# One 64-row buffer for both sides of the exponents' product, constant rows written once, convolution results in place, and a new order of steps in a Mamba-2 and ternary-FFN kernel

## Chip, cores and metric

The kernel runs on the 8 cores of one Trainium2 chip, each core on 2 of the 16 sequences, with the weights repeated on every core. No core talks to another. The metric is the device time of the slowest core in microseconds.

## What is computed

The reference, cut to what matters (16 sequences of 512 tokens, 256 features; 8 heads of 64; state size 128; all float32):

```
h = layernorm(x)
z, xBC, dt = split(h @ in_proj_w.T)               # 512, 512+128+128, 8
xBC = silu(conv4(xBC) * conv_w + conv_b)          # causal, 4 taps, per channel
xs, B, C = split(xBC)
dt = softplus(dt + dt_bias);  dA = exp(dt * -exp(A_log))
S_t = dA_t * S_{t-1} + (dt_t * xs_t) B_t          # per head, along the sequence
y_t = S_t C_t + D * xs_t
y = rms_norm(y * silu(z)) * norm_w
x = x + layernorm(h + y @ out_proj_w.T)
f = gelu(layernorm(x) @ ternary(W1).T + b1) @ ternary(W2).T + b2
x = x + layernorm(f)
```

## The kernel before

A core's 1024 tokens are 8 tiles of 128 (`t` = 0..7, four per sequence). Five engines run five hand-made instruction streams that meet only at semaphores. One list, `ORDER`, holds some 526 pairs (step name, number); each engine walks it and issues the steps it owns, so `ORDER` fixes the order of every engine's queue: a step that waits holds back all that stands behind it on its engine.

The steps in short. `ln1`, `u`, `uT`, `uT hi`, `uT lo`: first layer norm, transposition and a split of each operand into a high fp32r part and the low rest (products are sums of high and low products). `w hi`, `w lo`, `wout scale`, `wout hi`, `wout lo`: the same for the weights, on ACT and POOL. `conv in` q (PE): input product of channel tile q of 12 (6 per sequence) into one of four PSUM banks; the first three numbers are early halves, `conv in` i is q = i - 3 from there on. `tap0` and `tap1` (ACT) scale the bank for two of the four taps; `taps` i (DVE) adds the remaining taps for q = 2i and 2i+1; `add tap1` (POOL) adds the second tap for q < 10; `silu` q (ACT) ends the channel. `tap0` writes a ring of six `acc` buffers, `tap1` writes into `xbc`, and `silu` goes from `acc` to `xbc`.

The scan is done in chunks: for tile t a 128 x 128 matrix of decays for each head is exp of a difference of running sums. `softplus` 0 to 14 (DVE, with `softplus exp` on ACT) makes dt; `dt floor`, `step decay`, `sums`, `log dt`, `log dt rows` (POOL, into `lnd4`), `sum exps`, `head sums` make the running sums as rows in PSUM. `split sums` b (DVE) turns a half of these into high and low rows: for each group of two tiles 32 rows into `c_lhs` and 32 rows into `c_rhs`, whose other 32 rows are constant ones (set by POOL at the start). `diff lhs` g (ACT) multiplies `c_lhs` by a 0/1 column that selects a tile and writes 64 rows of `dlhs`; `diff rhs` (POOL) multiplies `c_rhs` by a column that selects a head and writes 64 rows of `drhs`. `diff` (PE) multiplies the two (rows 64 and up hold the causal mask, from `mask` on POOL) and `decay` (ACT) takes exp into `R`. `B and G`, `B G copy`, `mask G` prepare B and the product of B and C; `mix` (DVE) multiplies `R` by it; `x token`, `x state`, `skip` prepare x; `intra`, `state`, `inter`, `inter decay`, `scale state`, `new state`, `add inter`, `y` form the output and carry the state S.

Then `gate`, `gateT`, `gate hi`, `gate lo`, `gate square`, `gate mean`, `gate pow`, `project`, `attn out`, `attn stats`, `attn pow`, `x1`, `ln2 ...`, `u2`, `u2T ...`, and for pairs of tiles `up`, `gelu`, `hidden hi`, `hidden lo`, `down`, `ffn ...`, `residual`, `store`. `abs sum`, `abs sums`, `w1`, `w2` (DVE) make the weights ternary, `b2` (DVE) splits the second bias.

ACT holds one table of functions at a time; `use(table)` loads another where a step needs it (softplus, log and decay; silu; gelu).

Of the kernel before, what the change touches and what calls it, by code (L numbers as in the profile page):

```python
# [14 lines left out]
CONSTS = 13  # L15
# [31 lines left out]
    ("z", 0), ("wout hi", 0), ("softplus", 0), ("softplus", 1), ("softplus exp", 0), ("wout lo", 0), ("conv in", 9),  # L47
    ("softplus", 2), ("softplus", 3), ("softplus", 4), ("softplus", 5), ("z silu", 0), ("softplus", 6),
    ("softplus", 7), ("tap0", 5), ("softplus", 8), ("z", 1), ("add tap1", 2), ("softplus", 9), ("silu", 0),
    ("softplus", 10), ("softplus", 11), ("silu", 1), ("softplus", 12), ("softplus", 13), ("b2", 0), ("z silu", 1),  # L50
    ("softplus", 14), ("z", 2), ("dt floor", 0), ("step decay", 0), ("taps", 2), ("log dt", 0), ("tap0", 6),
    ("sums", 0), ("log dt rows", 0), ("sum exps", 0), ("chunk decay", 0), ("head sums", 0), ("add tap1", 3),
    ("conv in", 10), ("split sums", 0), ("z silu", 2), ("add tap1", 4), ("tap1", 6), ("z", 3), ("silu", 2),
    ("add tap1", 5), ("dt decay", 0), ("tap1", 7), ("silu", 3), ("head sums", 1), ("diff rhs", 0), ("z silu", 3),
    ("split sums", 1), ("xT", 0), ("diff lhs", 0), ("z", 4), ("diff rhs", 1), ("x token", 0), ("tap0", 7),
# [4 lines left out]
    ("x state", 1), ("new state", 0), ("abs sum", 1), ("taps", 4), ("skip", 1), ("inter", 1), ("diff rhs", 2),  # L60
    ("diff", 3), ("decay", 3), ("abs sums", 1), ("diff rhs", 3), ("diff lhs", 1), ("inter decay", 1), ("diff", 4),
    ("tap0", 10), ("w2", 0), ("B and G", 1), ("intra", 0), ("decay", 4), ("B G copy", 1), ("mask G", 1), ("xT", 2),
    ("B and G", 2), ("conv in", 14), ("z silu", 5), ("x token", 2), ("B G copy", 2), ("z", 6), ("scale state", 1),
    ("tap0", 11), ("mask G", 2), ("y", 0), ("silu", 6), ("add tap1", 7), ("state", 1), ("gate", 0), ("z silu", 6),
    ("diff lhs", 2), ("mix", 1), ("xT", 3), ("x state", 2), ("silu", 7), ("z", 7), ("new state", 1), ("taps", 5),
    ("add inter", 1), ("diff", 5), ("B and G", 3), ("decay", 5), ("x token", 3), ("diff", 6), ("add tap1", 8),
    ("B G copy", 3), ("gateT", 0), ("decay", 6), ("gate hi", 0), ("diff", 7), ("add tap1", 9), ("intra", 1),
    ("decay", 7), ("gate lo", 0), ("diff rhs", 4), ("inter", 2), ("y", 1), ("state", 2), ("silu", 8), ("skip", 2),
    ("gate", 1), ("z silu", 7), ("mix", 2), ("gateT", 1), ("mask G", 3), ("gate square", 0), ("project", 0),
    ("silu", 9), ("scale state", 2), ("skip", 3), ("gate hi", 1), ("inter decay", 2), ("silu", 10), ("intra", 2),  # L70
    ("silu", 11), ("gate lo", 1), ("add inter", 2), ("gate square", 1), ("new state", 2), ("B and G", 4), ("xT", 4),
    ("mix", 3), ("B G copy", 4), ("diff", 8), ("x token", 4), ("mask G", 4), ("inter", 3), ("gate mean", 0),
# [1490 lines left out]
```

## Time and profile before

| | us |
|---|---|
| median of 3 runs (lowest, highest) | 142.37 (141.85, 144.13) |
| profiled execution, its own time | 143.29 |
| its span, first to last instruction, slowest core | 141.6 |
| spans of all cores | 138.5 to 141.6 |
| busy: PE, DVE, ACT, POOL | 122.2, 117.4, 108.0, 95.2 |

The spans are measured inside one execution; 1.7 us lie around the slowest core's span. Busy times are sums over the whole span and hide that different stretches have different limits, so the rows below are mostly by stretch and by instruction. Core 3 is the slowest core, and is meant where no core is named.

### The profile page before, as it was taken

Reading aid. Unit: us, or ns where it says so; the run is one execution under the profiler, and the core shown is the slowest. Engines: PE = TensorE matmul, PEld = TensorE weight load, DVE = VectorE, ACT = ScalarE, POOL = GpSimd, SP = SyncE. Lnnn points to the kernel's source line nnn. Section 1 sums busy time; section 2 is a strip of 40 time slices with the busy share of each in tenths; the row PEclk is TensorE's granted clock in tenths of the full one; section 3 lists DMA queues with packets and bytes.
Section 4 is the critical chain, followed back from the end, with each engine's and each line's share of the span. In section 5 each row is a group of like instructions: output and inputs, shape, how many; then the busy total and the mean of one; then the engine's idle time right before and its main releaser. Section 6 shows DMA issues by size and latency. Waiting matters only on the chain.

```text
span 141.6 us, 2970 instructions; the slowest of 8 cores (138.5 to 141.6 us)
## 1 busy us (share of the span) xinstructions
PE 122.2 (86%) x937; PEld 100.4 (71%) x937; DVE 117.4 (83%) x258; ACT 108.0 (76%) x209; POOL 95.2 (67%) x125
## 2 busy tenths in 40 slices
PE   0327999887999989989898999999999999999970
PEld 0126986664787647755877578769899999999970
DVE  0566876879879999999999999999889979366983
ACT  3063499999998999899978375588767778898471
...
DMA packets 3571, 6.27 MB, mean 44 GB/s; under 512 B 610, under 2 KB 2788, under 8 KB 3300
## 3 DMA queue, kind: packets, MB, share of 16 engines
...
HBM read 5.03 MB, written 1.05 MB: 43 GB/s over the span
## 4 chain that ended last, share of the span: by engine, by line
DVE 32%; PE 27%; issue 12%; ACT 11%; POOL 8%; DMA 4%; DVEq 2%; SPq 1%; POOLq 0%; ACTq 0%
DVE acc L782 6%; DMA X<-x 4%; PE pC L1471 4%; DVE R L904 3%; PE pZ L1449 3%; PE pT L1273 3%; PE pC L1310 3%; PE pE L1379 2%; PE pZ L1345 2%; DVEq L728 2%; DVE w_t L870 2%; DVE uTl L997 2%; DVE wx_f L896 2%; DVE pZ L960 2%; POOL rs L552 2%
## 5 line engine op out<-in xcount | busy, mean ns | idle before, releaser
L782 DVE SCALAR_TENSOR_TENSOR acc<-pC,colp,acc 128x510 f32<-128x510 f32 (+2 forms) x24 | 16.4, 739 | 1.1 <-ACT acc L1104 1.0
L1252 ACT ACTIVATE w_f<-pC,colp 128x256 f32<-128x256 f32 x32 | 13.4, 472 | 4.5 <-PE pC L1471 3.1
L1471 PE MATMUL pC<-wz_hi,w_t 128*128 128x256 f32 x64 | 16.6, 295 | 0.1
L1471 PE MATMUL pC<-wz_lo,w_t 128*128 128x256 f32 x64 | 15.8, 283 | 0.0
L1310 PE MATMUL pC<-uTh,wx_hi 128*128 128x512 f32 (+1 forms) x28 | 11.8, 425 | 2.9 <-DVE uTl L765 2.9
L1057 ACT ACT_TABLE_LOAD x10 | 12.8, 1283 | 1.0 <-PEq L1556 0.8
L616 POOL TENSOR_TENSOR acc<-acc,xbc 128x511 f32<-128x511 f32 x10 | 13.1, 1328 | 0.1
L1471 PEld LDWEIGHTS pC<-wz_hi,w_t 128*128 128x128 f32 x64 | 12.2, 191 | 1.3 <-DVE wz_lo L984 0.9
L1471 PEld LDWEIGHTS pC<-wz_lo,w_t 128*128 128x128 f32 x64 | 12.3, 191 | 0.2 <-issue 0.2
L1170 ACT ACTIVATE R<-pE 128x512 f32<-128x512 f32 x16 | 9.6, 600 | 3.2 <-PE pE L1379 3.1
L904 DVE SCALAR_TENSOR_TENSOR R<-R,bg 128x1024 f32<-128x1024 f32 x8 | 11.4, 1427 | 0.0
L675 POOL TENSOR_TENSOR wx_f<-wx_f 128x512 f32<-128x512 f32 x6 | 8.9, 1486 | 2.7 <-DVE wx_f L896 2.4
L1310 PE MATMUL pC<-uTl,wx_hi 128*128 128x512 f32 (+1 forms) x28 | 10.7, 384 | 0.0
L701 POOL TENSOR_TENSOR uTl<-w_f,uTh 128x512 fp32r<-128x512 f32 x6 | 7.8, 1292 | 3.6 <-ACT uTh L1261 3.6
L1423 PEld LDWEIGHTS pY<-xtok,R 128*64 128x64 f32 x256 | 8.1, 138 | 2.9 <-DVE R L904 2.1
L1510 PE MATMUL pC<-w_t,uTh 128*128 128x256 f32 x40 | 10.0, 287 | 0.0
L1510 PE MATMUL pC<-w_t,uTl 128*128 128x256 f32 x40 | 9.7, 279 | 0.0
L1273 PE MATMUL pT<-ident,u 128*128 128x128 f32 x16 | 4.1, 360 | 6.5 <-DVE u L748 5.5
L1449 PE MATMUL pZ<-wout_hi,wx_hi 128*128 128x256 f32 x32 | 9.7, 302 | 0.0
L1379 PE MATMUL pE<-drhs,dlhs 128*128 128x512 f32 x16 | 7.9, 494 | 2.0 <-ACT R L1170 1.5
L997 DVE TENSOR_TENSOR uTl<-w_f,uTh 128x512 fp32r<-128x512 f32 x10 | 7.2, 718 | 2.9 <-ACT uTh L1261 2.7
L1423 PE MATMUL pY<-xtok,R 128*64 128x64 f32 x256 | 9.2, 225 | 0.4 <-DVE R L904 0.4
...
## 6 DMA issues: line engine op xcount, KB each, us to landing
...
```

The lines of the kernel that those rows point to most:

```text
L616: nc.gpsimd.tensor_tensor(acc[q % RING][:, 1:L], acc[q % RING][:, 1:L], xbc[q // CH][:, q % CH, 1:L], ALU.add).then_inc(tap1_added, 1)
L782: nc.vector.scalar_tensor_tensor(acc[q % RING][:, tap:L], conv_bank(q)[:, 0:L - tap], colp[:, w:w + 1], acc[q % RING][:, tap:L], ALU.mult, ...
L904: nc.vector.scalar_tensor_tensor(Rt, Rt, F32_MAX, bg[t % J][:, 1, :].unsqueeze(1).to_broadcast([P, NH, P]), ALU.min, ALU.mult).then_inc(mi ...
L997: nc.vector.tensor_tensor(hl[:, 2 * q:2 * q + 2, :], hf[q % 2][:], hh[:, 2 * q:2 * q + 2, :].bitcast(F32), ALU.subtract).then_inc(hl_ready ...
L1057: nc.scalar.preload_act_table_set(table)
L1252: nc.scalar.activation(hf[q % 2][:, c, :], pF[q % 2][:, c * HALF:(c + 1) * HALF], ACT.Gelu, bias=colp[:, m:m + 1]).then_inc(gelu_ready, 1)
L1310: nc.tensor.matmul(conv_bank(q)[:, half], wx_hi[:, m, c, :], part[:, c, cols], start=first, stop=False)
L1379: nc.tensor.matmul(pE[:], dlhs[:, t % TB, :], rhs.rearrange("p h t -> p (h t)"), start=True, stop=True).then_inc(diff_ps, 1)
L1423: last = nc.tensor.matmul(pY[half, cols], R[:, t % TB, h, half], xtok[t % XTOKS][:, cols], start=True, stop=True)
L1449: last = nc.tensor.matmul(pP[:, j * DM:(j + 1) * DM], part[t % J][:, c, :], w[:, c, :], start=(c, k) == (0, 0), stop=(c, k) == (KI - 1, 2))
L1471: last = nc.tensor.matmul(pF[q % 2][:, c2 * HALF:(c2 + 1) * HALF], w1_t[:, c, m * P:(m + 1) * P], part[n % 2][:, c, :], start=(c, k) == (0 ...
L1510: last = nc.tensor.matmul(f_out(n, j), part[:, c, j * P:(j + 1) * P], w2_t[:, c, :], start=False, stop=(c, j) in last_of_bank and part is hl)
```

## The change

Five things change together.

1. `c_lhs` and `c_rhs` become one buffer `csum` of 64 rows for each group: `split sums` writes all 64 rows with one instruction for each group of two tiles, 4 in all, not 8. The two blocks of constant rows of `dlhs` and `drhs` no longer are recomputed: a new DVE step `select` writes them once, 64 x 1024 and 64 x 512 elements, and `diff lhs` and `diff rhs` write 32 rows each.
2. `log dt rows` is one copy instead of four instructions, and its zero rows are set at the start. Two memsets of 64 x 512 go.
3. The taps are accumulated in `xbc` itself; only `tap1` has a ring (`tap1_of`), so `tap0` no longer waits for the ring and `tap1` waits for an `add tap1`.
4. The state of the second sequence's first tile is copied out of PSUM by ACT (`first state` 1), not by DVE (`new state` 4).
5. `ORDER` is another one: 527 pairs, the same steps but for `select` and `first state`.

```diff
-        acc = [sb(f"acc{i}", [P, L]) for i in range(RING)]
+        tap1_of = [sb(f"tap1_{i}", [P, L]) for i in range(RING)]
-        c_lhs = sb("c_lhs", [HALF_ROWS, GROUPS, P], F32R)
-        c_rhs = sb("c_rhs", [HALF_ROWS, GROUPS, P], F32R)
+        csum = sb("csum", [HALF_ROWS, GROUPS, P], F32R)
...
-            nc.gpsimd.memset(c_lhs[:].bitcast(F32), 1.0).then_inc(consts, 1)
-            nc.gpsimd.memset(c_rhs[:].bitcast(F32), 1.0).then_inc(consts, 1)
+            nc.gpsimd.memset(lnd4[:, :, 0:2], 0.0).then_inc(consts, 1)
...
-                for a in range(HALF_ROWS // RB):
-                    nc.gpsimd.tensor_scalar(lnd4[:, :, a, :], ...)
+                nc.gpsimd.tensor_copy(lnd4[:, :, 2:], rows.to_broadcast([P, GROUPS, 2, RB])).then_inc(lnd4_ready, 1)
...
+            def select(_):
+                own, left = slice(0, HALF_ROWS), slice(0, 2 * RB)
+                dve.wait_ge(mask_ready, 2)
+                dve.wait_ge(w_ld["cols"], 16)
+                nc.vector.tensor_copy(drhs[own], colp[own, HSEL].unsqueeze(2).to_broadcast([HALF_ROWS, NH, P])).then_inc(selected, 1)
+                nc.vector.tensor_copy(dlhs[left].rearrange("p (a k) t -> p a k t", k=PAIR),
+                                      colp[left, TSEL].unsqueeze(1).unsqueeze(3)
+                                      .to_broadcast([2 * RB, TB // PAIR, PAIR, P])).then_inc(selected, 1)
...
                 for k in range(PAIR):
-                    for dst, row in ((c_lhs, 0), (c_rhs, 2 * RB)):
-                        src = slice(k * HALF_ROWS + row, k * HALF_ROWS + row + 2 * RB)
-                        nc.vector.scalar_tensor_tensor(dst[row:row + 2 * RB, PAIR * b + k], c_hi[src],
-                                                       colp[src, LOW], pc[src], ALU.mult,
-                                                       ALU.add).then_inc(chl_ready, 1)
+                    src = slice(k * HALF_ROWS, (k + 1) * HALF_ROWS)
+                    nc.vector.scalar_tensor_tensor(csum[:, PAIR * b + k], c_hi[src], colp[src, LOW], pc[src],
+                                                   ALU.mult, ALU.add).then_inc(chl_ready, 1)
...
+            def first_state(_):
+                act.wait_ge(state_ps, states(TB) + 1)
+                act.wait_ge(inter_ps, states(TB))
+                nc.scalar.copy(S[:], pS[:]).then_inc(s_ready, 1)
```

The parts of the new order that the prediction speaks of, by engine (old; new):

```
POOL old: ln1 pow 1 | w lo 0 | w lo 1 | ln1 pow 2 | wdt lo | ln1 pow 3 | w lo 2 | mask | wout scale | add tap1 0, 1 | wout lo
POOL new: ln1 pow 1 | mask | w lo 0 | w lo 1 | ln1 pow 2 | wdt lo | ln1 pow 3 | w lo 2 | wout scale | add tap1 0 | wout lo | add tap1 1
POOL old: log dt rows | chunk decay | add tap1 3, 4, 5 | diff rhs 0, 1 | skip 0 | x state 0
POOL new: add tap1 3, 4, 5 | log dt rows | x state 0 | skip 0 | diff rhs 0, 1
DVE old:  softplus 0-13 | b2 | softplus 14 | dt floor | step decay | taps 2 | split sums 0 | dt decay | split sums 1 | taps 3 | w1 | mix 0
DVE new:  softplus 0-3 | taps 2 | softplus 4-14 | dt floor | step decay | dt decay | select | split sums 0 | taps 3 | split sums 1 | w1 | mix 0
DVE old:  mix 0 | new state 0 | taps 4 | inter decay 1 | w2 | scale state 1 | y 0 | gate 0 | mix 1 | new state 1 | taps 5 | gate lo 0 | y 1 | gate 1 | mix 2
DVE new:  mix 0 | new state 0 | taps 4 | scale state 1 | inter decay 1 | w2 | new state 1 | y 0 | gate 0 | mix 1 | mix 2 | gate lo 0 | y 1 | gate 1 | taps 5
ACT old:  log dt | tap0 6 | sum exps | z silu 2 | tap1 6 | silu 2 | tap1 7 | silu 3 | z silu 3 | diff lhs 0 | x token 0 | tap0 7 | silu 4, 5 | z silu 4 | decay 0 | B G copy 0 | decay 1
ACT new:  log dt | x token 0 | sum exps | z silu 2 | tap0 6, 7 | tap1 7 | z silu 3 | diff lhs 0 | silu 4 | x token 1 | silu 5 | z silu 4 | decay 0 | tap0 8 | decay 1 | diff lhs 1 | tap1 8 | B G copy 0
PE old:   conv in 9 | z 1 | z 2 | sums | head sums 0 | conv in 10 | z 3 | head sums 1 | xT 0 | z 4 | abs sums 0 | conv in 11 | B and G 0 | diff 0
PE new:   conv in 9 | z 1 | conv in 10 | xT 0 | conv in 11 | sums | z 2 | head sums 0 | z 3 | head sums 1 | xT 1 | z 4 | diff 0 | abs sums 0 | B and G 0
```

In the new order `b2` stands on DVE behind `gate` 6, and `first state` 1 on ACT between `gate square` 2 and `gate hi` 2. Ten table loads of ACT stand in either order. PE computes the same products in both.

## Rows read from the trace of the kernel before

**Rows 1.** Busy time by stretch, core 3 (columns: engine busy, instructions, granted clock)
```profile
30.00:48.00 18.00, 15.91 (x77) 12.27 (x76) 16.11 (x40) 17.42 (x31) 12.94 (x16) 1.00 0.01 2
48.00:84.00 36.00, 33.05 (x295) 23.60 (x294) 35.64 (x55) 30.39 (x57) 27.75 (x29) 1.00 0.01 2
84.00:132.00 48.00, 47.91 (x437) 43.95 (x436) 39.91 (x98) 36.60 (x82) 31.19 (x39) 1.00 0.04 13
```

**Rows 2.** DVE timeline, first `mix`: core 0, core 3
```profile
46.66 1.22 DVE L904 SCALAR_TENSOR_TENSOR R<-R,bg 128x1024 f32<-128x1024 f32 x1
...
48.41 1.22 DVE L904 SCALAR_TENSOR_TENSOR R<-R,bg 128x1024 f32<-128x1024 f32 x1
```

**Rows 3.** The `u` 1 step and POOL beside it: core 0, then core 3
```profile
8.71 0.73 DVE L759 TENSOR_SCALAR u<-X,mv,rs 128x256 f32<-128x256 f32 x2 [0.22 <-POOL rs L579]
...
10.04 2.24 DVE L759 TENSOR_SCALAR u<-X,mv,rs 128x256 f32<-128x256 f32 x2 [0.22 <-POOL rs L579]
...
10.17 3.79 POOL L596 TENSOR_TENSOR wx_lo<-wx_f,wx_hi 128x768 fp32r<-128x768 f32 x2 [0.16 <-ACT wx_hi L1074]
```

**Rows 4.** DVE timeline, core 3, from the softplus to the ternary weights
```profile
28.78 0.23 DVE L803 TENSOR_SCALAR pE<-pE 128x64 f32<-128x64 f32 x1 [0.82 <-ACT pE L1132]
...
32.11 0.59 DVE L886 CAST b2r<-b2f 1x256 fp32r<-1x256 f32 x2
...
33.18 0.23 DVE L821 SCALAR_TENSOR_TENSOR pE<-pE,sps 128x64 f32<-128x64 f32 x1
...
34.05 2.70 DVE L782 SCALAR_TENSOR_TENSOR acc<-pC,colp,acc 128x510 f32<-128x510 f32 x4
36.67 0.28 DVE L847 CAST xtok<-pG 128x128 fp32r<-128x128 f32 x1
...
39.76 0.29 DVE L847 CAST xtok<-pG 128x128 fp32r<-128x128 f32 x1 [1.06 <-PE pG L1367]
```

**Rows 5.** ACT timeline, core 3, the log, the first copy, steps behind it
```profile
34.31 0.26 ACT L1148 ACTIVATE sps<-sps 128x64 f32<-128x64 f32 x1
...
39.95 0.69 ACT L1157 ACTIVATE dlhs<-c_lhs,colp 64x128 fp32r<-64x128 f32 x2
...
45.12 0.37 ACT L1187 COPY bg<-pG 128x256 f32<-128x256 f32 x1
...
46.37 0.58 ACT L1181 COPY xtok<-pT 128x512 f32<-128x512 f32 x1
46.84 0.71 ACT L1114 ACTIVATE xbc<-pC,colp 128x511 f32<-128x511 f32 x1
47.42 0.61 ACT L1170 ACTIVATE R<-pE 128x512 f32<-128x512 f32 x1
47.90 0.80 ACT L1104 ACTIVATE acc<-pC,colp 128x512 f32<-128x512 f32 x1
```

**Rows 6.** POOL timeline, core 3, `log dt rows`
```profile
34.66 0.86 POOL L623 TENSOR_SCALAR lnd<-sps 128x64 f32<-128x64 f32 x4 [2.62 <-ACT sps L1148]
```

**Rows 7.** One step's price: groups of instructions by line
```profile
L852 DVE SCALAR_TENSOR_TENSOR c_lhs<-xtok,colp,pG x4: 333/338/344, 37.0 to 40.8; 32x128 fp32r<-32x128 f32 x4
L992 DVE CAST uTh<-w_f x4: 419/424/427, 128.5 to 134.4; 128x512 fp32r<-128x512 f32 x4
L945 DVE COPY S<-pE x2: 683/683/683, 49.5 to 80.2; 128x512 f32<-128x512 f32 x2
L904 DVE SCALAR_TENSOR_TENSOR R<-R,bg x8: 1214/1258/2561, 48.4 to 100.3; 128x1024 f32<-128x1024 f32 x8
```

**Rows 8.** The long `mix` 2 on DVE and POOL beside it, core 3
```profile
67.01 2.56 DVE L904 SCALAR_TENSOR_TENSOR R<-R,bg 128x1024 f32<-128x1024 f32 x1
...
66.18 1.05 POOL L661 TENSOR_TENSOR wx_f<-xtok,colp 128x512 f32<-128x512 f32 x1
67.18 0.30 POOL L668 TENSOR_SCALAR_AFFINE_SELECT bg<-bg 128x128 f32<-128x128 f32 x1
67.44 1.05 POOL L661 TENSOR_TENSOR wx_f<-xtok,colp 128x512 f32<-128x512 f32 x1
```

More of the change, by code:

```diff
@@ L14 @@
 EPS = 1e-5
-CONSTS = 13
+CONSTS = 12
 FAR = -2.0 ** 100
@@ L37 @@
 ORDER = [
-    ("ln1 first", 0), ("ln1 first", 1), ("ln1 pow first", 0), ("ln1 pow first", 1), ("u first", 0), ("u first", 1),
[8 rows of a table removed]
[L47 to L55, printed above, removed]
@@ L56 @@
-    ("taps", 3), ("skip", 0), ("abs sums", 0), ("conv in", 11), ("silu", 4), ("silu", 5), ("x state", 0),
[3 rows of a table removed]
[L60 to L72, printed above, removed]
-    ("project", 1), ("y", 2), ("diff rhs", 5), ("inter decay", 3), ("decay", 8), ("gate pow", 0), ("gate", 2),
@@ new lines @@
+    ("softplus", 4), ("conv in", 10), ("softplus", 5), ("tap1", 6), ("softplus", 6), ("add tap1", 5), ("softplus", 7),
+    ("softplus", 8), ("z silu", 1), ("softplus", 9), ("xT", 0), ("softplus", 10), ("softplus", 11), ("conv in", 11),
+    ("softplus", 12), ("softplus", 13), ("softplus", 14), ("dt floor", 0), ("step decay", 0), ("log dt", 0),
+    ("x token", 0), ("sums", 0), ("log dt rows", 0), ("z", 2), ("sum exps", 0), ("dt decay", 0), ("select", 0),
+    ("x state", 0), ("head sums", 0), ("z silu", 2), ("skip", 0), ("tap0", 6), ("split sums", 0), ("z", 3),
@@ new lines @@
+    ("tap0", 7), ("taps", 3), ("diff rhs", 0), ("tap1", 7), ("head sums", 1), ("z silu", 3), ("xT", 1),
+    ("diff rhs", 1), ("diff lhs", 0), ("z", 4), ("silu", 4), ("x token", 1), ("add tap1", 6), ("silu", 5),
+    ("split sums", 1), ("diff", 0), ("abs sums", 0), ("z silu", 4), ("w1", 0), ("skip", 1), ("B and G", 0), ("z", 5),
+    ("decay", 0), ("tap0", 8), ("diff", 1), ("conv in", 12), ("decay", 1), ("diff lhs", 1), ("tap1", 8), ("diff", 2),
+    ("B G copy", 0), ("xT", 2), ("decay", 2), ("mask G", 0), ("chunk decay", 0), ("mix", 0), ("tap0", 9),
@@ new lines @@
+    ("state", 0), ("add tap1", 7), ("tap1", 9), ("conv in", 13), ("new state", 0), ("abs sum", 1), ("taps", 4),
+    ("diff rhs", 2), ("diff", 3), ("inter", 1), ("x token", 2), ("x state", 1), ("decay", 3), ("conv in", 14),
+    ("tap0", 10), ("scale state", 1), ("diff rhs", 3), ("inter decay", 1), ("abs sums", 1), ("diff", 4), ("w2", 0),
+    ("B and G", 1), ("decay", 4), ("intra", 0), ("B G copy", 1), ("mask G", 1), ("B and G", 2), ("state", 1),
+    ("z silu", 5), ("xT", 3), ("silu", 6), ("x state", 2), ("z", 6), ("x token", 3), ("B G copy", 2),
@@ new lines @@
+    ("new state", 1), ("diff lhs", 2), ("y", 0), ("diff", 5), ("z silu", 6), ("mask G", 2), ("add inter", 1),
+    ("gate", 0), ("z", 7), ("mix", 1), ("decay", 5), ("gateT", 0), ("gate square", 0), ("diff", 6), ("mix", 2),
+    ("intra", 1), ("diff rhs", 4), ("gate hi", 0), ("decay", 6), ("gate lo", 0), ("B and G", 3), ("tap0", 11),
+    ("diff", 7), ("y", 1), ("B G copy", 3), ("decay", 7), ("add tap1", 8), ("gate", 1), ("taps", 5), ("intra", 2),
+    ("add tap1", 9), ("z silu", 7), ("gateT", 1), ("silu", 7), ("inter", 2), ("skip", 2), ("silu", 8), ("project", 0),
@@ new lines @@
+    ("diff lhs", 3), ("skip", 3), ("gate hi", 1), ("gate square", 1), ("diff rhs", 5), ("gate lo", 1), ("state", 2),
+    ("silu", 9), ("inter decay", 2), ("silu", 10), ("xT", 4), ("scale state", 2), ("add inter", 2), ("silu", 11),
+    ("project", 1), ("new state", 2), ("gate mean", 0), ("mask G", 3), ("y", 2), ("diff", 8), ("gate pow", 0),
+    ("B and G", 4), ("decay", 8), ("mix", 3), ("B G copy", 4), ("diff", 9), ("x token", 4), ("mask G", 4),
+    ("decay", 9), ("attn out", 0), ("x state", 4), ("diff", 10), ("gate", 2), ("xT", 5), ("decay", 10),
```

140 lines of the change are left out of this document (71 added, 69 removed), and 23 rows, old and new, of the table ORDER.

## The prediction

> **What bounds the kernel now.** I read the busy time by stretch first. It shows two regimes: from 48 to 84 us DVE is busy 35.64 of 36 us and PE 33.05, so DVE leads and PE loses 2.95 us in small gaps; from 84 to 132 us PE is busy 47.91 of 48 and DVE 39.91, so PE leads [rows 1]. Ahead of that, from 30 to 48 us, ACT is the fullest with 17.42 of 18, and both DVE and PE have some 2 us of gaps [rows 1]. PE computes the same products in both kernels. So nothing that is won behind 84 us on DVE, ACT or POOL moves the end, and what is won ahead of it counts only as far as PE's gaps shrink. Second, the start of the first `mix` on two cores: core 0 has it at 46.66 and ends its span at 139.8, core 3 at 48.41 and ends at 141.6 [rows 2]. Both take about 93.2 us from there: the spread between cores arises ahead of it, and the rest repeats. Third, where it arises: on core 0 step `u` 1 takes 0.73 us, on core 3, whose X landed later, 2.24 us, with POOL's `w lo` beside it (3.79 us) [rows 3]. Two DVE instructions on SBUF data waited for POOL there.
>
> **The change, part by part.** All times are on core 3's clock.
>
> The start. Two memsets leave POOL ahead of the first norm; what follows waits for X, so they are worth nothing. `mask` (some 2.4 us) moves ahead of `w lo`; on a late core `u` 1 would then meet short instructions of 0.3 us, as the one in [rows 8], and not `w lo`, up to 1.5 us less (2.24 - 0.73) [rows 3], though X's later halves land at about 14 us on every core and DVE's `taps` 0 come behind them, which eats most of it. I count 0 for a usual core, 0.5 for a late one, and 0 to -1 in the range; if the cover of X's later halves were missing, `mask` would cost PE's first full `conv in` up to its 2.4 us, since `w lo` 0 comes later.
>
> Softplus to log. `tap0` 5 now stands ahead of `softplus exp`, 0.7 us of ACT [rows 5], of which about 0.3 shows: softplus 2 at 29.05, not 28.78 [rows 4]. From there to softplus 14 it was 4.40 us (28.78 to 33.18) [rows 4]; `b2` goes (32.11 to 33.18, 1.07 us) and `taps` 2 comes in (34.05 to 36.67, 2.62 us) [rows 4]: 5.95 us, so softplus 14 starts at 35.0 and the log at about 35.5, not 34.31 [rows 5]. This is 1.2 us later. Three ACT `silu` now stand ahead of it and wait for POOL's tap additions; these end near 31.7 by my count and ACT reaches the table load at 34, so they stay covered.
>
> Rows and split. `log dt rows` took 0.86 us for four [rows 6]; one copy of twice the elements of one of them is 0.25 to 0.5: 0.4 to 0.6 us less, but `sum exps` and `z` 2 (1.4 us on PE) now release `head sums` 0, so I count 0. `split sums` loses four of eight instructions at 0.34 [rows 7]: 1.4 us less on DVE. `select` is not in the trace. Its copies have 1024 and 512 elements a partition. The nearest row is an SBUF cast of 512 in 0.42 us [rows 7], which makes 0.75 + 0.42 = 1.2 us; the high bound is a `mix` of 1024 in 1.21 [rows 7] and half of it, 1.9. To either comes what POOL's `x state` 0 and `skip` 0 (1.05 us each [rows 8]), which become ready at the same moment, do to it. Two DVE instructions beside POOL took 2.24 us, one of them slipping in ahead [rows 3]; I take 1.2 + 1.05 = 2.2, range 1.2 to 4.0.
> Here the Trainium skill speaks against this change: "SBUF — State Buffer", section "SBUF: two separate sides", says that VectorE in a two-port mode, or with two SBUF inputs, and GpSimd take one port pair as an exclusive lock, so the second fully blocks. The trace agrees: `mix` 2 took 2.56 us and not 1.21, beside POOL's 1.05, 0.30 and 1.05, and ended 1.1 us after the last of them [rows 8]. By that rule alone `select` is 1.2 or 3.3 us, by who comes first.
>
> To the first `mix`. With the log at 35.5, `sum exps` ends near 36.6, `dt decay` at 36.8, `select` at 39.0, `split sums` 0 (one cast at 0.3, two at 0.34) at 40.0, `taps` 3 at 42.6, `split sums` 1 at 43.6, and `w1` (4.0 us in the trace: 44.4 to 48.4) at 47.6. The old idle of 1.06 us [rows 4] goes, since `taps` 3 now fill it. But ACT sets the `mix`: from log to `B G copy` 0 were 10.81 us (34.31 to 45.12) [rows 5]. The new order takes out `tap1` 6, `silu` 2 and 3 (0.58 + 2 x 0.53) and puts in ahead of the copy `x token` 1 (0.47), `tap0` 8 (0.66), `decay` 1 (0.48), `diff lhs` 1 (0.58) and `tap1` 8 (0.58), each from start to start [rows 5]: 2.77 - 1.64 = +1.1. So the copy starts at 35.5 + 11.9 = 47.4, ends 47.8, `mask G` 0 adds 0.3 [rows 8], and `mix` 0 starts at 48.1, not 48.41: 0.3 us won out of some 2.1 us of DVE work (1.07 + 1.4 + 1.06 - 1.2 and the wait). The rest is a wait for `B G copy` 0 or gone to POOL. What is queued behind it on DVE is `new state` 0, for which PE's `inter` 1 waits.
>
> Ring and first state. `tap0` and `tap1` wait for older steps either way: 0, bounds -0.3 and +0.3. `new state` 4 was 0.68 us, 0.60 from start to start, on DVE inside its full stretch [rows 7]; on ACT the 0.58 us, as of the copy at 46.37 in [rows 5], lie in 5.6 us of idle time (30.39 of 36) [rows 1]. Worth 0.6 on DVE; if ACT were late there, `inter` 5 would wait up to 0.6.
>
> The order from 48 to 84 us. The sets of DVE steps are the same. What differs is whom they meet. The old `mix` 2 lost 2.56 - 1.21 = 1.35 us to POOL [rows 8]; in the new order it stands right behind `mix` 1, six steps earlier, where POOL has `x state` 2, `mask G` 2 and `add inter` 1, with gaps in between. I take the wait as gone, and keep as bounds that it stays, or that two such waits come. `decay` 5 must be ready by then; by my count it ends near 61.0 and `mix` 2 is due at 60.8, so nothing to speak of is lost. `b2` (1.07) lands behind 84 us, where DVE has 8 us of idle time [rows 1]: 0, and up to 1.0 if PE's first `down` waits for it.
>
> **The sum.** DVE would reach 84 us of the old clock 0.3 + 0.6 + 1.35 = 2.25 us earlier. PE must give its gaps for this: 2.95 us from 48 to 84, and 2.09 from 30 to 48 [rows 1]. PE gains its own 1.3 or so early, as `conv in` 10 and 11 and `xT` 0 now fill the waits between `z` steps, but gaps at waits for ACT and DVE stay. I take 1.3 of the 2.25. The profiled execution (143.29, span 141.6) would come to 142.0; against the median of 142.37, on which usual rather than late cores weigh, 142.37 - 1.3 = 141.1.
>
> **The rivals.** *Given back*: DVE's lead is real, but PE's new order waits as long elsewhere (`conv in` 14 behind `taps` 4 holds `diff` 4, which holds ACT), and PE is full behind 84 anyway. For it: only 5 us of gaps in 54. Against it: PE's gaps ahead of 48 are filled by work without new inputs. 142.4, within 0.4. *Slower*: the port. `select` waits behind both POOL steps (1.2 + 2.1 = 3.3, not 2.2) and splits end at 44.7, `w1` at 48.7, so `mix` 0 is 0.3 late; and `mix` 1 and 2, now side by side, each meet POOL's 1.0 to 1.3 us instructions: 2 x 1.35 against the old 1.35. In all +0.3 + 1.35 - 0.6 = +1.05: 143.4. It decides from the point at which the new waits exceed 2.0 us more than I count. For it: nothing in the order keeps the two engines apart. Against it: of eight old `mix` only one waited (median 1258 ns) [rows 7]. *More*: PE keeps nearly all of its own gaps filled, 2.95 of them gone: 142.37 - 3.0 = 139.4. For it: all of DVE's 2.25 and the late cores' 0.5. Against it: PE's gaps are waits for three engines. *Not what it says*: the saved instructions lie in idle time and the order alone acts; this is contained in the first two.
>
> **How the numbers follow.** Forecast 0.52, given back 0.20, slower 0.14, more 0.14. The likeliest gives 141.1. The range reaches from just below *more* (139.3) to *slower* (143.4); it leaves out the outer halves of both. About 2% is what a measurement of this kernel can tell from no change: 139.5 and 145.2. Faster by that needs *more* in full: 0.12. Slower by that needs double the price of the port rival: 0.03. Within: 0.85.
>
> **What would show it.** Right: log at 35 to 36 on core 3's clock (1.2 later than now against softplus 2's start), eight `split` instructions become four, `mix` 0 follows `mask G` 0 by less than 0.3 us with DVE idle ahead of it, `mix` 2 below 1.4 us, 92 to 92.5 us from `mix` 0 to the end, PE's gaps between 30 and 84 us down from 5.0 to under 4. Wrong: `select` above 3 us, a long `mix` 1, 4 or 5, PE with gaps behind 84, or a `down` 0 that waits for `b2`.

## The result and the profile after

The changed kernel takes 146.73 us in the median of five executions (146.23 to 153.34), the kernel before 142.37 us beside it. A few executions run slower with some cores at a lower clock (in the one of 153.34 two cores had 0.87); they are left out of every ratio, and the one of e6 (146.81) is left out of its median too. The ratio is 1.0309, 95% interval 1.0285 to 1.0333: 4.4 us slower. The forecast was 141.1 us in a range of 139.3 to 143.4. The sign was wrong and the range missed.

First the cores of the changed kernel: span and mean granted clock.

```profile
core 0: 143.3 us, clock 1.000
...
core 3: 144.1 us, clock 1.000
...
core 7: 145.0 us, clock 0.980
```

All eight are longer than before, and five of them have a clock of 0.98 to 0.99, which no core had before (0.991 to 1.000). Most of what follows is from core 0, whose clock is undisturbed.

Then the busy time by stretch, core 0 of the kernel after, to be laid beside [rows 1] (columns as there).

```profile
30.00:48.00 18.00, 15.96 (x79) 12.08 (x77) 15.02 (x34) 17.40 (x31) 10.76 (x12) 1.00 0.00 1
48.00:84.00 36.00, 31.77 (x293) 23.03 (x292) 34.73 (x51) 30.32 (x57) 27.79 (x29) 1.00 0.01 2
84.00:132.00 48.00, 45.11 (x415) 41.09 (x414) 41.86 (x100) 34.78 (x78) 29.08 (x38) 1.00 0.02 7
```

The two cores reach their steps at different times (softplus 2 starts at 26.85 and 28.78), so DVE's 15.02 and 16.11 us in the first row hold different steps. Counted on core 0 from softplus 2 to the start of `mix` 0, DVE works 17.2 us where it worked 17.6, and idles 3.0 where it idled 2.0: little was saved there, and more than that is waited away. PE's gaps grew from 2.95 to 4.23 us between 48 and 84, and behind 84, where PE had been full (47.91 of 48), there are now 2.89 us of gaps. DVE's steps by line (core 7) name the suspect: the `mix` group has a mean of 1746 ns for eight, where it was 1427 on core 3 of the kernel before; the medians are alike, 1243 ns (core 0) and 1258 [rows 7], so a few of the eight are long.

```profile
L913 DVE SCALAR_TENSOR_TENSOR R<-R,bg 128x1024 f32<-128x1024 f32 x8 | 14.0, 1746 | 1.6 <-POOL bg L672 1.4
```

Its longest one is `mix` 5. The timelines of DVE, POOL and PE around it, core 0, kernel after (start, duration, engine, line, operation, in brackets the idle time before it and what ended it):

```profile
81.12 0.69 DVE L905 TENSOR_TENSOR wx_f<-pG,ecum 128x512 f32<-128x512 f32 x1 [0.19 <-PE pG L1424]
81.73 4.19 DVE L913 SCALAR_TENSOR_TENSOR R<-R,bg 128x1024 f32<-128x1024 f32 x1
85.84 0.68 DVE L922 TENSOR_TENSOR pY<-pY,wx_f 128x512 f32<-128x512 f32 x1
86.56 0.69 DVE L930 TENSOR_TENSOR wz_f<-pY,sz 128x512 f32<-128x512 f32 x1
```
```profile
79.29 1.03 POOL L644 TENSOR_TENSOR drhs<-csum,colp 32x512 fp32r<-32x512 f32 x1
80.29 0.28 POOL L672 TENSOR_SCALAR_AFFINE_SELECT bg<-bg 128x128 f32<-128x128 f32 x1
80.55 2.04 POOL L665 TENSOR_TENSOR wx_f<-xtok,colp 128x512 f32<-128x512 f32 x2
82.55 1.03 POOL L656 TENSOR_TENSOR wout_f<-xtok,dtdec 128x512 f32<-128x512 f32 x1
83.56 1.28 POOL L679 TENSOR_TENSOR wx_f<-wx_f 128x512 f32<-128x512 f32 x1
89.11 1.11 POOL L555 TENSOR_TENSOR rs<-ve,mhalf 128x2 f32<-128x2 f32 x1 [4.28 <-DVE ve L738]
```
```profile
84.71 0.40 PE L1392 MATMUL pE<-drhs,dlhs 128*128 128x512 f32 x1
87.40 1.15 PE L1436 MATMUL pY<-xtok,R 128*64 128x64 f32 x32 [2.29 <-DVE wz_f L930]
```

`mix` 5 takes 4.19 us where an undisturbed one takes 1.21. The record shows no wait ahead of it: it counts as started at 81.73, so the wait is inside its duration and not in a bracket. POOL runs six instructions without a break from 79.29 to 84.84 (`diff rhs` 7, `mask G` 5, `skip` 4 and 5, `x state` 5, `add inter` 5), and `mix` 5 ends at 85.92, 1.08 us behind the last. It came while the fourth of them ran; two more were let through ahead of it. Behind `mix` 5 on DVE stand `y` 4 (L922) and `gate` 4 (L930); PE's `intra` 5 (L1436) writes the one pY that `gate` 4 must first have read, and waits 2.29 us with DVE's L930 as its releaser. POOL, in turn, then idles 4.28 us: it hurried for nobody.

Third, the clock, from the windows of the same stretch. Core 7 of the kernel after (the first column pair is the window and its length; the third-last field is the granted clock):

```profile
86.00:88.00 2.00, 0.26 (x9) 0.29 (x11) 1.97 (x4) 0.08 (x1) 0.00 (x0) 1.00 0.00 0
88.00:90.00 2.00, 2.00 (x34) 1.88 (x30) 1.89 (x8) 0.00 (x0) 0.54 (x1) 0.53 0.00 0
90.00:92.00 2.00, 2.00 (x8) 1.07 (x7) 1.49 (x4) 0.59 (x1) 1.31 (x4) 0.61 0.00 0
```

After PE's gap of 2.30 us the granted clock of core 7 fell close to the lower of its two levels (0.53 of full speed, 0.50 being 1.2 of 2.4 GHz); the two windows make some 3.4 us at 0.50. Cores 0, 3 and 5 had the same gap and kept 1.00. From `mix` 0 to the end core 0 takes 96.3 us, core 3 96.4 (clock 1.000), core 7 97.7 and cores 1, 2, 4 and 6 97.6 (clock 0.98 to 0.99); before it was 93.2. So `mix` 5 costs each core its PE gap, and those that lose the clock 1.3 us on top; the slowest core is one of these.

Last, the steps ahead of it, core 7 of the kernel after, ACT and DVE:

```profile
33.60 0.26 ACT L1155 ACTIVATE sps<-sps 128x64 f32<-128x64 f32 x1 [0.24 <-DVE sps L850]
...
46.50 0.36 ACT L1199 COPY bg<-pG 128x256 f32<-128x256 f32 x1
```
```profile
34.97 0.68 DVE L843 CAST drhs<-colp 64x1024 fp32r<-64x1024 f32 x1
35.57 1.26 DVE L844 CAST dlhs<-colp 32x512 fp32r<-32x512 f32 x1
...
37.06 0.72 DVE L862 SCALAR_TENSOR_TENSOR csum<-xtok,colp,pG 64x128 fp32r<-64x128 f32 x2
...
47.34 1.26 DVE L913 SCALAR_TENSOR_TENSOR R<-R,bg 128x1024 f32<-128x1024 f32 x1 [1.37 <-POOL bg L672]
```

The log starts 6.49 us behind softplus 2 (27.11), forecast 6.45; `select` takes 1.9 us, forecast 2.2; `mix` 0 waits 1.37 us for the masked G, as forecast, but starts 20.2 us behind softplus 2, where it was 19.6 before [rows 2, 4] and 19.05 was forecast. ACT's copy comes 12.90 us behind the log and not 11.9.

Since cores start their work at different times (their X lands at different times), all comparisons below count from softplus 2 of core 0, and the medians of the slowest core stand beside them. All in us; "end" is the end of core 0's span. e2 is on core 7, one of its two cores at full clock.

```
kernel                     softplus2-mix0  mix0-mix1  mix5 took  softplus2-end  median  ratio to before
before                         19.6          11.0       1.24        112.8       142.37
after                          20.2          12.4       4.19        116.5       146.73  1.031
e1  x state 5 behind mix 5     20.2          12.4       1.95        114.4       144.16  1.013
e2  old code, new order        20.4          12.4       4.02        116.4       146.97  1.031
e3  new code, old order        20.3          11.2       1.36        113.9       143.47  1.008
e4  before, skip 3 held        19.6          11.0       1.28        111.9       141.94  0.996
e5  e1 + two moves             19.1          14.6       1.94        114.2       144.33  1.015
e6  after, mix 5 later         20.2          12.4       2.00        115.1       144.64  1.020
e7  e3, select early           19.4          11.2       1.35        112.8       144.39  1.015
e8  e7, skip 3 held            19.5          11.2       1.36        112.3       144.06  1.013
e9  e8, select on ACT          19.6          11.2       1.35        112.7       141.89  0.993
e10 e1 + one of e5's moves     19.1          12.9       1.95        113.6       143.10  1.003
e11 e10, skip 5 held           19.1          12.9       1.21        113.1       142.69  1.001
e12 before, x state 5 early    19.6          11.0       2.24        113.8       143.76  1.006
```

The kernel before had 142.28 in the runs beside e1 to e4, 142.29 beside e5 to e8, 142.58 beside e9 to e12.

### The profile page after: what moved, and what is told of

It is laid out like the page before. It is cut to its first block, busy times and chain, and to the rows that moved or that the text cites. A ratio compares the mean times of both kernels' runs of the same rounds, so it can differ in the third digit from the quotient of the medians.

```text
span 145.0 us, 2977 instructions; the slowest of 8 cores (143.0 to 145.0 us)
## 1 busy us (share of the span) xinstructions
PE 122.5 (84%) x937; PEld 100.4 (69%) x937; DVE 119.0 (82%) x255; ACT 109.4 (75%) x210; POOL 93.9 (65%) x121
## 4 chain that ended last, share of the span: by engine, by line
PE 40%; ACT 23%; DVE 16%; issue 12%; POOL 3%; DMA 2%; DVEq 1%; POOLq 0%; ACTq 0%
PE pC L1484 7%; PE pT L1285 6%; PE pC L1322 5%; PE pC L1523 4%; PE pZ L1462 4%; PE pE L1445 4%; DVE xbc L786 3%; ACT L1064 3%; ACT R L1177 3%; PE pY L1436 3%; ACT xbc L1110 3%; ACT tap L1121 2%; ACT wx_hi L1212 2%; PE pE L1523 2%; ACT xbc L1127 2%
## 5 line engine op out<-in xcount | busy, mean ns | idle before, releaser
L786 DVE SCALAR_TENSOR_TENSOR xbc<-pC,colp,xbc 128x510 f32<-128x510 f32 (+2 forms) x24 | 16.4, 741 | 0.2 <-ACT tap L1121 0.2
L913 DVE SCALAR_TENSOR_TENSOR R<-R,bg 128x1024 f32<-128x1024 f32 x8 | 14.0, 1746 | 1.6 <-POOL bg L672 1.4
L619 POOL TENSOR_TENSOR xbc<-xbc,tap 128x511 f32<-128x511 f32 x10 | 13.7, 1382 | 0.6 <-DVE xbc L786 0.5
L1436 PE MATMUL pY<-xtok,R 128*64 128x64 f32 x256 | 9.8, 232 | 3.3 <-DVE wz_f L930 3.3
L1436 PEld LDWEIGHTS pY<-xtok,R 128*64 128x64 f32 x256 | 8.7, 144 | 5.0 <-issue 4.7
L644 POOL TENSOR_TENSOR drhs<-csum,colp 32x512 fp32r<-32x512 f32 x8 | 8.6, 1073 | 2.2 <-PE pE L1392 2.1
L1322 PEld LDWEIGHTS pC<-uTh,wx_hi 128*128 128x128 f32 x28 | 6.3, 226 | 4.9 <-issue 2.5
```

The source lines that it names most:

```text
L619: nc.gpsimd.tensor_tensor(conv_out(q)[:, 1:L], conv_out(q)[:, 1:L], tap1_of[q % RING][:, 1:L], ALU.add).then_inc(tap1_added, 1)
L786: nc.vector.scalar_tensor_tensor(conv_out(q)[:, tap:L], conv_bank(q)[:, 0:L - tap], colp[:, w:w + 1], conv_out(q)[:, tap:L], ALU.mult, ALU.add
L913: nc.vector.scalar_tensor_tensor(Rt, Rt, F32_MAX, bg[t % J][:, 1, :].unsqueeze(1).to_broadcast([P, NH, P]), ALU.min, ALU.mult).then_inc(mi ...
L1322: nc.tensor.matmul(conv_bank(q)[:, half], wx_hi[:, m, c, :], part[:, c, cols], start=first, stop=False)
L1436: last = nc.tensor.matmul(pY[half, cols], R[:, t % TB, h, half], xtok[t % XTOKS][:, cols], start=True, stop=True)
```

## The experiments

**e1: is it `mix` 5 beside POOL's row?** The changed kernel, in `x_for_state` on POOL:

```diff
+                    if t == 5:
+                        pool.wait_ge(mix_ready, 6)
```

> The changed kernel with one wait more: on GpSimd, x state 5 waits until mix 5 is done, so that GpSimd's back-to-back run of skip 4, skip 5, x state 5, add inter 5 breaks behind skip 5. Theory A (mix 5 is locked out by that run: 4.20 us and not 1.21, PE then has a gap of 2.3 us and loses its clock for some us on part of the cores): mix 5 falls to 2.1 us or less, PE's gap near 86 us goes, no granted clock below 1 behind it, time about 143.8 (3 us less than 146.73). Theory B (the loss is spread over the new order, the lockout lies beside PE's own backlog): mix 5 gets short as well, but the time stays above 145.8.

Measured 144.16 (143.74 to 145.61), ratio 1.0133, interval 1.0058 to 1.0208. Core 0, `mix` 5 and the POOL steps around it:

```profile
81.52 1.95 DVE L915 SCALAR_TENSOR_TENSOR R<-R,bg 128x1024 f32<-128x1024 f32 x1
...
80.34 2.04 POOL L667 TENSOR_TENSOR wx_f<-xtok,colp 128x512 f32<-128x512 f32 x2
83.64 1.05 POOL L658 TENSOR_TENSOR wout_f<-xtok,dtdec 128x512 f32<-128x512 f32 x1 [1.26 <-DVE R L915]
```

POOL's row now ends at 82.38, `mix` 5 ends at 83.47, again 1.09 behind it, and the cores of the profiled execution keep a clock of 0.991 or more. One wait is worth 2.6 of the 4.4 us (146.73 to 144.16; 2.1 us on core 0 from softplus 2), though POOL is made later by it.

**e2 and e3: the code or the order?** e2 is the kernel before with the new `ORDER` (without `select`, and `new state` 4 for `first state` 1); e3 is the changed kernel with the old `ORDER`, `select` put ahead of `split sums` 0.

```diff
-    ("conv in", 10), ("split sums", 0), ("z silu", 2), ("add tap1", 4), ("tap1", 6), ("z", 3), ("silu", 2),
+    ("conv in", 10), ("select", 0), ("split sums", 0), ("z silu", 2), ("add tap1", 4), ("tap1", 6), ("z", 3), ("silu", 2),
```

> The kernel before with the new order of steps alone (select left out, new state 4 where first state 1 stands). Theory A, the order alone carries the loss: 146.2 to 147.5, with a long mix 5 of about 4.2 us and ratio 1.03. Theory C, the new instructions (select with its long second copy, in-place taps, the copy of the state on ACT) carry it: within 1 us of 142.4.

> The changed kernel's instructions in the old order (select stands ahead of split sums 0, first state 1 in the place of new state 4). Theory A: no longer than before; DVE loses 1.4 us of split sums and 0.6 of the state copy, gains 1.9 of select, so 141.6 to 142.6, with mix 5 at 1.25 us and mix 2 still at 2.5. Theory C: 145 or more.

e2: 146.97 (146.00 to 147.82), ratio 1.0313, interval 1.0257 to 1.0369, with a `mix` 5 of 4.02 us: the order alone is enough for the whole loss. e3: 143.47 (143.32 to 144.22), ratio 1.0081, interval 1.0049 to 1.0112: the new code in the old order loses 1.2 us, which its expectation missed. Its `select` on core 0:

```profile
33.28 1.00 DVE L842 CAST drhs<-colp 64x1024 fp32r<-64x1024 f32 x1
34.20 1.51 DVE L843 CAST dlhs<-colp 32x512 fp32r<-32x512 f32 x1
```

That is 2.4 us beside POOL's tap addition (4.40 us for three from 32.45), and softplus 2 to `mix` 0 is 0.6 longer than before. The four instructions saved were 1.4 us, so `select` is the likely cost; e3 alone does not part it from the in-place taps and the state's copy on ACT, which e7 to e9 take up.

**e4: the old lockout, taken out.** The kernel before, in POOL's `skip`, with nothing else changed:

```diff
+                if t == 3:
+                    pool.wait_ge(mix_ready, 3)
```

> The kernel before with one wait more: skip 3 on GpSimd waits until mix 2 is done, so that GpSimd's run of skip 2, mask G 3, skip 3 beside mix 2 breaks. Theory A says that time of DVE ahead of 84 us counts in full or nearly: mix 2 falls from 2.56 to about 1.5 us and the time by 0.5 to 1.0, to about 141.7. The rival, that PE is the limit and DVE's microseconds there are covered: 142.4, with PE's gaps between 48 and 84 us unchanged.

Measured 141.94 (141.04 to 142.03), ratio 0.9956, interval 0.9921 to 0.9991. `mix` 2 falls from 2.57 to 1.31 us, and softplus 2 to the end by 0.8 on core 0; the medians differ by 0.3. The prediction's 1.35 us for this wait was the right size for the step, and a quarter to six tenths of it reaches the end. One thing the wait does not explain: `mix` 2 got in behind `skip` 2, ahead of `mask G` 3 (1.27 us for 0.29), though the wait stands only in `skip` 3, one step later.

```profile
64.78 1.04 POOL L663 TENSOR_TENSOR wx_f<-xtok,colp 128x512 f32<-128x512 f32 x1
65.78 1.27 POOL L670 TENSOR_SCALAR_AFFINE_SELECT bg<-bg 128x128 f32<-128x128 f32 x1
```

**e5 and e10: what holds the stretch ahead of `mix` 5.** e1 with ACT's `B G copy` 0 moved from behind `diff lhs` 1 to ahead of it, and (in e5 only) DVE's `scale state` 1 from ahead of `w2` to behind it.

```diff
-    ("decay", 0), ("tap0", 8), ("diff", 1), ("conv in", 12), ("decay", 1), ("diff lhs", 1), ("tap1", 8), ("diff", 2),
-    ("B G copy", 0), ("xT", 2), ("decay", 2), ...
+    ("decay", 0), ("tap0", 8), ("diff", 1), ("conv in", 12), ("decay", 1), ("B G copy", 0), ("diff lhs", 1), ("tap1", 8), ("diff", 2),
+     ("xT", 2), ("decay", 2), ...
-    ("tap0", 10), ("scale state", 1), ("diff rhs", 3), ("inter decay", 1), ("abs sums", 1), ("diff", 4), ("w2", 0),
+    ("tap0", 10),  ("diff rhs", 3), ("inter decay", 1), ("abs sums", 1), ("diff", 4), ("w2", 0), ("scale state", 1),
```

> The changed kernel with the wait of the first experiment (x state 5 behind mix 5) and two steps moved in the order: B G copy 0 right behind decay 1 (ahead of diff lhs 1 and tap1 8 on ACT), and scale state 1 behind w2 on DVE as in the old order (it took 1.42 us beside GpSimd and not 0.7). Theory A2 (what is left of the loss, 144.16 against 142.28, is DVE time ahead of 84 us: the wait of mix 0 for mask G 0, and small lockouts): mix 0 0.9 to 1.2 us earlier against softplus 2, mix 0 to mix 1 from 12.4 to 11.8, time 142.4 (1.8 less than 144.16). Rival (PE's new order is the limit there): 143.5 to 144.2, with DVE idle appearing elsewhere.

> The changed kernel with x state 5 behind mix 5, and ScalarE's B G copy 0 behind decay 1 instead of behind diff lhs 1 (one of the two moves of the run before that had both). Theory A2 (the copy's place holds mix 0 and all behind it): mix 0 about 1.0 us earlier counted from softplus 2, and the time is 143.2 (144.2 less 1.0). Rival A3 (mix 0 only waits for something that is early enough otherwise: the new state and diff lhs 1, which is now later, take the microsecond back): mix 0 earlier by the same, mix 1 at the same distance from softplus 2 as with x state 5 moved alone, and the time is 143.9 to 144.4.

e5: 144.33 (143.28 to 144.98), ratio 1.0149, interval 1.0079 to 1.0220, a little above what its expectation gave to either theory: nothing won over e1. e10: 143.10 (142.74 to 144.84), ratio 1.0034, interval 0.9995 to 1.0073: 1.1 us less than e1 (0.8 on core 0 from softplus 2), near theory A2's number. Core 0 of e5, DVE:

```profile
45.79 1.26 DVE L915 SCALAR_TENSOR_TENSOR R<-R,bg 128x1024 f32<-128x1024 f32 x1 [0.26 <-POOL bg L674]
48.16 0.69 DVE L954 COPY S<-pE 128x512 f32<-128x512 f32 x1 [1.11 <-PE pE L1447]
...
56.79 1.53 DVE L945 TENSOR_TENSOR S<-S,etot 128x512 f32<-128x512 f32 x1
```

In both, `mix` 0 comes 1.1 us earlier, and `new state` 0 then idles 1.1 us for PE. In e10 `mix` 0 to `mix` 1 grows by 0.5 only, so half of it is kept on core 0. Part of what is kept is another wait gone: `scale state` 1, not moved in e10, took 1.42 us beside POOL in the kernel after and takes 0.68 here, since it comes at another moment. In e5 `scale state` 1, moved by hand, met another POOL step (L945, 1.53 us where 0.69 is undisturbed) and now stands right ahead of the new state that PE's products wait for: `mix` 0 to `mix` 1 is 1.6 longer than in e10. One bad move hid one good one, which only the run with one of them showed.

**e6: the queue behind the locked-out step.** The changed kernel, `mix` 5 moved behind `y` 4 and `gate` 4.

```diff
-    ("mix", 5), ("decay", 13), ("skip", 5), ... ("B G copy", 6),
-    ("gate hi", 3), ("gate", 4), ("x state", 5), ...
+     ("decay", 13), ("skip", 5), ... ("B G copy", 6),
+    ("gate hi", 3), ("gate", 4), ("mix", 5), ("x state", 5), ...
```

> The changed kernel with one step moved: on DVE mix 5 stands behind y 4 and gate 4 and not ahead of them, no wait added. GpSimd's run is as long as before, so mix 5 should still end about 86.3 us (1.1 us behind add inter 5). Theory A (what costs is what is queued behind the locked-out instruction: y 4 and gate 4, for which PE's intra 5 waits): PE's gap of 2.3 us near 86 us shrinks and the time falls by 0.5 to 1.5, to 145.2 to 146.2. Rival (mix 5 itself is what PE waits for): 146.7 within 0.4.

Measured 144.64 (three executions: 144.38, 144.64, 146.48), ratio 1.0204, interval 1.0123 to 1.0285. With three so far apart the size is uncertain (0.2 to 2.4 us below 146.73), and the trace carries the reading. On core 0 `mix` 5 runs from 84.63 to 86.63 (2.00 us) and ends 59.1 us behind softplus 2, as in the kernel after (85.92 - 26.85); yet softplus 2 to the end is 1.4 us shorter (115.1 for 116.5; seven of e6's cores have 115.1 to 115.4). PE's gap ahead of `intra` 5 is 0.86 us for 2.29, and what ends it is now `mix` 5 itself (R, L913). The 1.4 us were not `mix` 5's own delay but that of `gate` 4, queued behind it.

**e7, e8, e9: the new code's own price, in the old order.** e7 is e3 with `mask` behind `ln1 pow` 1 and `select` behind `uT lo` 1; e8 adds e4's wait; e9 is e8 with `select` as an ACT step, behind `uT hi` 1.

```diff
# e7, against e3 (the places that the two steps leave are not shown)
+    ("uT", 0), ("ln1", 1), ... ("ln1 pow", 1), ("mask", 0), ("a log", 0), ("w hi", 1),
...
+    ("uT lo", 1), ("select", 0), ("conv in", 2), ...
# e9, against e8
-    ("uT lo", 1), ("select", 0), ("conv in", 2), ...
+    ("conv in", 0), ("u", 1), ("w lo", 0), ("uT", 1), ("w hi", 2), ("conv in", 1), ("uT hi", 1), ("select", 0), ("w lo", 1),
...
-                nc.vector.tensor_copy(drhs[own], colp[own, HSEL].unsqueeze(2).to_broadcast([HALF_ROWS, NH, P])).then_inc(selected, 1)
+                nc.scalar.copy(drhs[own], colp[own, HSEL].unsqueeze(2).to_broadcast([HALF_ROWS, NH, P])).then_inc(selected, 1)
```

> The changed kernel's instructions in the old order, but mask behind ln1 pow 1 on GpSimd as in the new order, and select behind uT lo 1 on DVE, where DVE waits some 2 us for the rows of X. Theory D (the loss of 0.8% of the new instructions in the old order is select, 2.0 to 2.2 us on DVE in front of split sums 0): the first mix comes 0.6 to 1.0 us earlier against softplus 2, time 142.0 to 142.6 (143.47 with select late). Rival (the in-place taps or the copy on ACT cost it): 143.0 to 143.5.

> As the one before, with skip 3 on GpSimd behind mix 2. Expected 0.4 to 0.9 below it, as that wait gave 0.34 on the kernel before: 141.4 to 141.9, so no more than 0.5 below the kernel before with the wait alone (141.94). If the new instructions are worth something once select is out of the way, it is below 141.4.

> The new code in the old order, with the masks written behind the first two square-root steps, the select's two copies moved from VectorE to ScalarE (behind the third-to-last early transpose copy, where ScalarE waits for TensorE and a weight load), and the fourth skip term held behind mix 2. Theory D (in the old order the select is the new code's cost, and it is only a matter of whose time it takes): VectorE is free of it, softplus 2 stays at about 27 us, softplus 2 to mix 0 is about 19.4 us, and the time is 141.2 to 141.9, just under the kernel before (142.3). Rival (the rows that ScalarE feeds are late in turn: it holds the two copies, 2 to 3 us, ahead of the weight splits that the step projection waits for): softplus 2 at 28 us or later, and the time is 142.5 to 143.5. Rival (the split's six instructions gain nothing): softplus 2 to mix 0 as before, 19.6 or more, and the time is that of the old code with the skip held (141.9) or above.

e7: 144.39 (143.79 to 144.95), ratio 1.0149, interval 1.0102 to 1.0196. e8: 144.06 (143.54 to 144.51), ratio 1.0125, interval 1.0080 to 1.0170. e9: 141.89 (141.32 to 143.51), ratio 0.9931, interval 0.9906 to 0.9956: faster than both kernels by a small, measurable amount (0.7%), though not told apart from e4 (0.9956), whose one wait it contains. `select` on DVE in e7 (core 0) with POOL's `w lo` beside it, and on ACT in e9 (core 3):

```profile
11.95 1.23 DVE L842 CAST drhs<-colp 64x1024 fp32r<-64x1024 f32 x1
13.10 2.07 DVE L843 CAST dlhs<-colp 32x512 fp32r<-32x512 f32 x1
...
10.80 4.09 POOL L598 TENSOR_TENSOR wx_lo<-wx_f,wx_hi 128x768 fp32r<-128x768 f32 x2
```
```profile
11.55 1.04 ACT L1153 CAST drhs<-colp 64x1024 fp32r<-64x1024 f32 x1
12.49 0.62 ACT L1154 CAST dlhs<-colp 32x512 fp32r<-32x512 f32 x1
```

On DVE the two copies took 3.2 us beside `w lo` and pushed the norms of the third and fourth row blocks back: softplus 2 was at about 29.0 where e3 had 26.8. Behind softplus 2 all went as theory D had it (19.4 us to `mix` 0), and the time was worse all the same, above what either theory gave. The delay also opened a gap of up to 2.17 us in PE, ending at 17 to 18 us, and on four of the eight cores of e7 the granted clock was 0.50 for 3.4 us behind it (no core of e3 shows this). e8's wait was worth 0.3 us again (144.39 to 144.06), but e8, being built on e7, missed its 141.4 to 141.9 by 2.2. On ACT, which POOL did not hold up, they took 1.6 us, and softplus 2 stayed at 26.3 to 27.7. The time is in theory D's range and `mix` 0 is not: the split's saving gave nothing, softplus 2 to `mix` 0 is 19.6 as before, which was the second rival. DVE's second split, core 3 of e9:

```profile
37.69 0.29 DVE L850 CAST xtok<-pG 128x128 fp32r<-128x128 f32 x1 [1.78 <-PE pG L1380]
```

It starts 10.97 us behind softplus 2 (26.72); in the kernel before it was 10.98 (39.76 - 28.78) [rows 4]. The 0.7 us saved on the first split became 0.7 us more of idle time ahead of the second (1.78 for 1.06): PE's `head sums` 1 decides. From softplus 2 to the end e9 takes 112.5 to 112.7 us on its eight cores and the kernel before 112.4 to 113.0, so most of the 0.7 us by which e9's median is lower is not in the stretch that this document follows; where it lies is open.

**e11: the rest of `mix` 5.** e10, and e1's wait in `skip` for t == 5 as well.

> The same kernel as the one before it in this call, with skip 5 on GpSimd also held behind mix 5. Theory A (GpSimd's two-input instructions on SBUF keep mix 5 locked out; with x state 5 moved alone mix 5 still took 1.95 us where an undisturbed one takes 1.22): mix 5 takes 1.2 to 1.3 us and the time is 0.4 to 0.8 below that of the kernel before it in this call. Rival (add inter 5, which stands behind skip 5 on GpSimd and is held with it, is needed by y 5): mix 5 takes 1.2 but y 5 waits, and the time is the same or higher.

Measured 142.69 (142.20 to 145.24), ratio 1.0009, interval 0.9983 to 1.0036. `mix` 5 takes 1.21 us, and the time is 0.4 less than e10's.

**e12: is POOL's row enough?** The kernel before, `("x state", 5)` moved in its `ORDER` to ahead of `("skip", 5)`.

> The kernel before with one edit: x state 5 stands ahead of skip 5 in its order, so that GpSimd runs diff rhs 7, x state 5, skip 5 and add inter 5 without a break beside mix 5, as the changed kernel does. Theory A (this row of GpSimd work makes the loss, whatever the code and the rest of the order are): mix 5 goes from 1.3 to between 3.3 and 4.4 us, TensorE idles 1.5 to 2.3 us behind it, and the time is 144.3 to 145.0 (2.0 to 2.6 more than before). Rival (the old order covers it: TensorE has other work beside mix 5): mix 5 is long all the same, and the time is 142.2 to 142.8.

Measured 143.76 (143.34 to 143.96), ratio 1.0061, interval 1.0031 to 1.0090, below the 144.3 expected. Core 0, POOL, DVE and PE:

```profile
82.13 1.04 POOL L652 TENSOR_TENSOR wout_f<-xtok,dtdec 128x512 f32<-128x512 f32 x1
83.13 1.04 POOL L661 TENSOR_TENSOR wx_f<-xtok,colp 128x512 f32<-128x512 f32 x1
84.32 2.08 POOL L675 TENSOR_TENSOR wx_f<-wx_f 128x512 f32<-128x512 f32 x1
```
```profile
83.02 2.24 DVE L904 SCALAR_TENSOR_TENSOR R<-R,bg 128x1024 f32<-128x1024 f32 x1
```
```profile
85.31 1.15 PE L1423 MATMUL pY<-xtok,R 128*64 128x64 f32 x32 [0.76 <-DVE R L904]
```

The row that I meant to build broke: `add inter` 5 was not ready, POOL had a gap of 0.15 us at 84.17, and `mix` 5 went through in it, ending at 85.26 (1.09 behind 84.17); `add inter` 5 then was the one that waited (2.08 us for 1.28). So `mix` 5 grew by 1.0 us and not by 2 to 3, and the span from softplus 2 by the same 1.0. In a smaller dose the mechanism holds in the old order and old code too: here a microsecond more of `mix` 5 was a microsecond of time.

## Why the prediction was wrong

The loss, term by term: 146.73 falls to 144.16 when `x state` 5 is held (2.6 us: the larger part of `mix` 5's lockout, PE's gap and the clock), to 143.10 when `B G copy` 0 is put before `diff lhs` 1 (1.1), to 142.69 when `skip` 5 is held (0.4). That leaves 0.1 to the kernel before of that batch (142.58), within the measurement; on core 0 from softplus 2 it leaves 0.3 (113.1 for 112.8). The second term is not `B G copy` 0 alone: `scale state` 1 lost 0.7 us with it.

*What bounds the kernel*: right in substance, but its conclusion was one-sided. That nothing won behind 84 us counts is true; a loss there counts in full, since PE has no gap to take it. The prediction never priced that.

*Start, softplus, log*: right where it shows. Softplus 2 is at 26.3 to 27.5 (27.0 before on core 0, 28.8 on core 3, a late one); the log comes 6.49 us behind it for 6.45.

*`select`*: 1.9 us for 2.2 in the new order, within bounds; the second copy met POOL as forecast (1.26 us). In the old order it was 2.4, more than the 1.4 that the split gave (e3).

*To the first `mix`*: the mechanism was right (it waits for the copy and the mask, with DVE idle 1.37 us), the size was off. From log to copy the term "+1.1" measured +2.1: the five added steps took 3.2 us from start to start and not 2.77, and the rest of the list some 0.5 more than it had; ACT had no idle time in which to lose it. Thus `mix` 0 came 0.6 later against softplus 2, and not 0.6 earlier (19.05 for 19.6). e10 shows it to be the second largest term.

*First state on ACT*: not tested by itself; e2 without it (146.97) and the changed kernel (146.73) can't be told apart.

*The order from 48 to 84 us*: this is the step that failed. "I take the wait as gone" was right for `mix` 2: 1.23 us for 2.57. "Keep as bounds that it stays, or that two such waits come" was wrong in kind and size. The price of a lockout was taken as 1.35 from one instance, as if it belonged to the `mix`. It depends on POOL's queue. [Rows 8] already had a `mix` that two more POOL steps were let past, as the prediction itself noted (it ended 1.1 us after the last of them): with six POOL steps next to each other in the new order, `diff rhs` 7 to `add inter` 5, the price is 3.0 us (4.19 - 1.21). The remark that of eight old `mix` only one waited was read from a median: `mix` 3 and `mix` 7 (1.32 and 1.38 us on core 0) met POOL too. The prediction walks POOL's steps beside `mix` 1 and 2 and stops there; `mix` 5 lay at the edge of the stretch that it took to matter.

*The rivals*: *slower* named the mechanism, port waits of `mix`, but at `mix` 1 and 2 and with 1.35 each, so 143.4 at the top of the range. It did come at `mix` 1 too (1.62 for 1.22). *Not what it says* was the truest: the order alone acts (e2), and the code's saving is waited away (e9); it was given no time of its own. What would show it wrong was listed: "a long mix 1, 4 or 5, PE with gaps behind 84". Both came.

The rule of the Trainium skill, "SBUF — State Buffer", section "SBUF: two separate sides", that such a step of VectorE (two SBUF inputs) and one of GpSimd lock each other out, fits every long `mix` of the traces as far as the direction goes. If the one that waits gets in as soon as the instruction that it met has ended, `mix` 5 gets in at 82.59 and takes 2.1 us; the trace has 4.19. By the same reading `mix` 2 before would take 1.4 us and not 2.56, so the prediction's "the trace agrees" held for the lockout and not for its length. The measurement decides: the wait of `mix` 5 lasted through the row.

What stays open: when a `mix` gets in between two adjoining POOL instructions. `mix` 5 (kernel after, e2) and `mix` 2 (before, e3, e12) did not; `mix` 3 and `mix` 7 before and `mix` 2 of e4 did, as did, it seems, the first of `select`'s copies in e7 (1.23 us) between two of `w lo`. That the whole row must pass is therefore what happened to `mix` 5, not a law. Open is also which cores lose their clock after the same gap.
